# A decoder block: the last context chunk of a batch split between the next tile's turns, its load ahead of the piece fetches, and three batches of the second norm moved into the last tile

## The diff under test

The fourth context chunk (index DC - 1) of the next batch is no longer split at the end of a batch's third tile, but in its fourth tile, by ScalarE and VectorE behind the turns w,n,0 and w,n,1. In the third tile SyncE issues first all stores of pieces, then the loads of parts 3 to 5 of the next batch, then the piece fetches; part 6 is loaded in the fourth tile, ahead of its pieces. Of the second norm, the aggregation of the first three batches moves to the end of tile 14, their roots to ScalarE ahead of tile 15, and their normalisation to VectorE in tile 15, between the low parts of the turns; the routing keeps the fourth batch.

```diff
                 def pieces(first, last):
                     for g in range(first, last):
                         store(g)
-                        if g >= 2 and g - 2 + NB < first_piece[NT]:
-                            fetch(g - 2 + NB)
+                        fetch_ahead(g)
...
-                    pieces(first_piece[n], first_piece[n + 1])
                     if qt == TT - 2 and b + 1 < B:
-                        for part in range(RING, DC + RING):
+                        for g in range(first_piece[n], first_piece[n + 1]):
+                            store(g)
+                        for part in range(RING, DC + RING - 1):
                             load_next(b + 1, part)
+                        for g in range(first_piece[n], first_piece[n + 1]):
+                            fetch_ahead(g)
+                    elif qt == TT - 1 and b + 1 < B:
+                        load_next(b + 1, DC + RING - 1)
+                        pieces(first_piece[n], first_piece[n + 1])
+                    else:
+                        pieces(first_piece[n], first_piece[n + 1])
...                     # ScalarE, tile(n)
                     hi_turned(("w", n, 0))
                     hi_turned(("w", n, 1))
+                    if qt == TT - 1 and b + 1 < B:
+                        hi_context(b + 1, DC - 1)
...
                     if qt == TT - 2 and b + 1 < B:
-                        for c in range(1, DC):
+                        for c in range(1, DC - 1):
                             hi_context(b + 1, c)
...
-                for n in range(NT):
+                for n in range(NT - 1):
                     tile(n)
+                for b in range(B - 1):
+                    root_x2(act, b)
+                tile(NT - 1)
...                     # VectorE, tile(n)
                     lo_turned(("w", n, 0))
                     lo_turned(("w", n, 1))
+                    if qt == TT - 1 and b + 1 < B:
+                        lo_context(b + 1, DC - 1)
+                    if n == NT - 1:
+                        normalise_x2(dve, 0)
...
+                    if n == NT - 1:
+                        normalise_x2(dve, 1)
                     lo_turned(("w", n, 3))
+                    if n == NT - 1:
+                        normalise_x2(dve, 2)
...
                     if qt == TT - 2 and b + 1 < B:
-                        for c in range(DC):
+                        for c in range(DC - 1):
                             lo_context(b + 1, c)
...
+                    if n == NT - 2:
+                        for k in range(B - 1):
+                            aggregate_x2(dve, k)
...                     # routing, ScalarE
-            for b in range(B):
-                x2_root(act, b)
+            x2_root(act, B - 1)
...                     # routing, VectorE
-            for b in range(B):
-                x2_aggregate(dve, b)
-            x2_normalise(dve, 0)
+            x2_aggregate(dve, B - 1)
+            x2_normalise(dve, B - 1)
...
             for b in range(B):
-                if b + 1 < B:
-                    x2_normalise(dve, b + 1)
                 for c in range(DC):
```

More of the change, by code:

```diff
@@ L717, in layer_norm, with cross_attention @@
     return gather, aggregate, root_and_scale if by_scalar else root, normalise, normed
-def cross_attention(nc, sem, rows, x1_norm, ctxT, ctx_rows, mask, w_experts, w_split, split_steps, gather_x2):
+def cross_attention(nc, sem, rows, x1_norm, ctxT, ctx_rows, mask, w_experts, w_split, split_steps, x2_norm):
     with ExitStack() as ctx:
@@ L728, in cross_attention @@
         _, aggregate, root, normalise, normed = x1_norm
+        gather_x2, aggregate_x2, root_x2, normalise_x2, _ = x2_norm
         RING = 3
@@ L865, in store, with fetch_ahead @@
                     sp.dma_start(in_memory(g)[1], piece[:, g % NB, :, :].bitcast(F32)).then_inc(piece_out[g % NB], 16)
+                def fetch_ahead(g):
+                    if g >= 2 and g - 2 + NB < first_piece[NT]:
+                        fetch(g - 2 + NB)
                 def pieces(first, last):
@@ L2114, in decoder_block @@
         x2_norm = layer_norm(nc, sem, ctx, rows, "norm2")
-        cross_attention(nc, sem, rows, x1_norm, ctxT, ctx_rows, mask, w_experts, w_split, split_steps, x2_norm[0])
+        cross_attention(nc, sem, rows, x1_norm, ctxT, ctx_rows, mask, w_experts, w_split, split_steps, x2_norm)
         experts(nc, sem, rows, x2_norm, w_experts, w_split, gate_wT, expert_bias, out)
```

## The computation

```python
# B, T, D = 4, 512, 512; 1601 context rows; 16 experts of width 256, 4 per token
x = layernorm(x + self_attention(x, Wq, Wk, Wv, Wo))          # 16 heads, causal, rope

scores = einsum('bsd,bmd->bsm', x, ctx) / sqrt(D)             # ctx: (4, 1601, 512)
scores = where(mask, scores, -1e30)
readout = einsum('bsm,bmd->bsd', softmax(scores), ctx)
x = layernorm(x + where(any(mask, axis=-1), readout, 0))      # the second norm

gate = sigmoid(x @ gate_w.T)                                  # routing: top 4 of gate + bias
x = layernorm(x + routed_experts(x, gate) + shared_expert(x))
```

## Where the time went without the edit

| what | value |
|---|---|
| time, median of 3 runs | 1492.63 us (1491.56 to 1495.46) |
| profiled execution: its own time, its span | 1484.37 us, 1482.7 us |
| TensorE matmul busy | 1312.1 us, 88% |
| VectorE, ScalarE, GpSimd busy | 839.9, 709.2, 390.8 us |
| mean granted clock of TensorE | 0.947 |
| granted clock in the 19th and 20th of 40 slices (667 to 741 us) | 8 and 7 tenths, 9 in the slices around them |
| scores of a tile and one context chunk, 12 matmuls, as at 725.89 us | 2.44 us |

### Its profile

The page is one execution under the profiler, slowest core; times in us unless marked ns, Lnnn a source line. Parts: engine busy times, 40 slices in busy tenths (PEclk is TensorE's granted clock), DMA queues, the critical chain, the costliest instruction groups (busy, mean ns, idle before and its releaser), DMA issues. The chain is left out here.

```text
span 1482.7 us, 22215 instructions
## 1 busy us (share of the span) xinstructions
PE 1312.1 (88%) x7473; PEld 1041.5 (70%) x7473; DVE 839.9 (57%) x1764; ACT 709.2 (48%) x1589; POOL 390.8 (26%) x491
## 2 busy tenths in 40 slices
PE   5899999999999858999899997896999999899960
PEld 4666676666676447888788786785788887788850
DVE  6777677676766556665666655684333333233316
ACT  4777577577747624444344533422333333233323
POOL 0234223234322320100101000102454553555420
PEclk9999999999999879999999999998999999999985
DMA  4212111112110035677667574416888999985657
GB/s 184 100 44 89 54 58 43 72 44 84 46 57 1 1 129 195 214 241 264 221 224 256 186 252 147 187 61 241 287 200 269 272 229 316 276 205 109 108 92 298
DMA packets 96907, 235.59 MB, mean 159 GB/s; under 512 B 10584, under 2 KB 47452, under 8 KB 93856
## 3 DMA queue, kind: packets, MB, share of 16 engines
q1 hardware_dynamic: 78960, 188.96, 36.4%
q0 software_dynamic: 17840, 45.22, 14.8%
HBM read 146.20 MB, written 87.95 MB: 158 GB/s over the span
## 5 line engine op out<-in xcount | busy, mean ns | idle before, releaser
L1993 PE MATMUL e_both_ps<-e_w,e_x_t 128*128 x948 | 243.8, 406 | 9.3 <-DMA e_w<-w_split 9.3
L1993 PEld LDWEIGHTS e_both_ps<-e_w,e_x_t 128*128 128x128 f32 x948 | 174.6, 191 | 46.4 <-issue 9.7
L506 PE MATMUL proj_ps<-wqkv,x_sp 128*128 128x384 f32 x768 | 172.1, 354 | 10.8 <-DVE wqkv L378 10.8
L1860 POOL DMA_INDIRECT acc_rows<-e_y,token_row x79 | 125.4, 1587 | 174.7 <-ACT e_y L1904 85.6
L1173 PE MATMUL c_score_ps<-ct,x_t 128*128 128x402 f32 x768 | 160.8, 363 | 0.0
L263 POOL TENSOR_SCALAR_AFFINE_SELECT p_t<-p_t 128x128 f32<-128x128 f32 x256 | 95.8, 387 | 218.8 <-ACT p_t L355 215.0
L1196 PE MATMUL c_out_ps<-cr,weigh_t 128*128 128x512 f32 (+1 forms) x624 | 149.8, 397 | 1.4 <-DVE weigh_t L1014 1.4
L1173 PEld LDWEIGHTS c_score_ps<-ct,x_t 128*128 128x128 f32 x768 | 142.8, 196 | 5.6 <-issue 4.5
L506 PEld LDWEIGHTS proj_ps<-wqkv,x_sp 128*128 128x128 f32 x768 | 130.5, 193 | 12.6 <-issue 11.0
L1929 DVE TENSOR_TENSOR e_x_t<-e_turn_ps,e_x_t 128x512 fp32r<-128x512 f32 x79 | 54.6, 692 | 147.0 <-ACT e_x_t L1891 131.8
L1196 PEld LDWEIGHTS c_out_ps<-cr,weigh_t 128*128 128x128 f32 (+1 forms) x624 | 115.8, 188 | 28.7 <-issue 1.7
(11 more groups left out here) (233 smaller groups left out, 2267.2 us busy)
## 6 DMA issues: line engine op xcount, KB each, us to landing
e_w<-w_split SPq DMA_DIRECT2D x15, 3072.0 KB, 12.1
w_split<-c_piece SPq DMA_DIRECT2D x96, 384.0 KB, 3.6
c_piece<-w_experts SPq DMA_DIRECT2D x96, 192.0 KB, 3.7
raw<-ctxT SPq DMA_DIRECT2D x16, 800.5 KB, 4.4
w_split<-rows SPq DMA_DIRECT2D x24, 512.0 KB, 3.5
raw<-ctx_rows SPq DMA_DIRECT2D x16, 768.0 KB, 5.3
acc_rows<-rows SPq DMA_DIRECT2D x8, 1024.0 KB, 12.0
rows<-w_experts SPq DMA_DIRECT2D x24, 256.0 KB, 2.8
```

Source lines behind the costliest of these rows:

```text
L506: mm = nc.tensor.matmul(proj_ps[:, tt, 0:GW], x_sp[:, xs, c, tt * P:(tt + 1) * P], wqkv[:, ws, c, hg * GW:(hg + 1) * GW], start=(c == 0 an ...
L1860: nc.gpsimd.indirect_dma_start(acc[m % 2], bass.IndirectOffsetOnAxis(ap=token_row[:, 1, m:m + 1], axis=0), y[:, m % YB, :], None, compute_ ...
L1993: mm = nc.tensor.matmul(both_ps[:, m % 2, :], x_t[:, m % 2, xs, c * P:(c + 1) * P], weights(slot, ws, c * GU, (c + 1) * GU), start=(c == 0 ...
```

## Expected

TensorE was taken to bound the cross attention almost without gaps; 7.8 + 2 + 1.9 = 11.7 us at best, less 2 us for a new wait, led from 1492.63 to 1483 us, range 1478 to 1490.

## Measured

| kernel | median of its runs | lowest to highest |
|---|---|---|
| before, 4 runs | 1493.97 us | 1491.56 to 1495.46 |
| changed, 4 runs | 1477.72 us | 1476.45 to 1479.25 |

The two traces differ by less than the runs: 1474.8 us of span against 1482.7.

A forecast was written before the change was run, and what follows sets the result against it.

The forecast's parts named there:

- 7.8 us of waits in the cross attention: Tiles 3, 7, 11: TensorE's three waits for softmax weights, 7.8 us, should go with the fourth context chunk behind two turns.
- 2 us of slow clock behind them: Behind tile 7's 3.29 us wait, twelve matmuls took 4.37 us against 2.44; some 2 us return if the clock doesn't fall.
- 1.9 us of the second norm: Start of routing: three batches normalised in the last tile let the logits start earlier, counted as 1.9 us net.
- The deduction: In the three last tiles of batches: 2 us taken off the 11.7 us gain for a new wait somewhere.
- the base that it started from: Whole kernel before the change: median 1492.63 us of three runs, from which the forecast gain was subtracted.
- The chunk in time for the fourth quarter of the scores: Last tiles of three batches: the moved chunk, needed about 6 us later, is ready with 1 us to spare.
- its strongest way to a slower kernel: Three tiles: ScalarE blocks on a late piece, TensorE waits 4 us or more each, clock falls; about 1497 us, slower 0.05.
- its own terms, 2.8 less 1: Start of routing: logits could start 2.8 us earlier; third batch's norm probably delays the last row's write about 1 us.
- the cadence behind the first logits would stay the same: Routing: the later batches' cadence is set by TensorE and stays, so the 1.9 us counted is kept.

## Looking back

### Why the prediction was wrong, and what of it was right

The prediction added 7.8 us of waits in the cross attention, 2 us of slow clock behind them and 1.9 us of the second norm to 11.7 us, took off 2 us, and so came from 1492.63 to 1483 us; 1477.72 us was measured. Seven executions were traced: the kernel before twice, the changed kernel twice, and one each with the norm alone, with the chunk alone, and with the piece fetches put back. "The last tiles" are those of the first three batches, tiles 3, 7 and 11 of 16. The deduction failed, and the base that it started from; the 1.9 us of the norm failed the other way.

**The main cause of the gain is the context chunk that left the head of VectorE's stream.** The prediction held that in the last tile of three batches a turn of softmax weights waits because VectorE is held by the fourth context chunk, whose load lands late. That was right. Before, VectorE stood idle 4.38 us in front of that chunk in tile 7, and TensorE 3.29 us behind it; in tiles 3 and 11 TensorE waited 1.58 and 2.95 us. With the chunk behind the first two turns all three waits are gone. In three traces with the chunk in its old place the cross attention took 362.3 us in the mean, in four with the new place 352.9: 9.4 us, against a forecast of 7.8 us of waits and 2 us of slow clock. The split comes out too: TensorE's busy time there, for the same 1736 matmuls, fell from 344.4 to 342.3 us in the mean, so 2.1 us are faster matmuls and 7.3 us are idle time that went. With this part alone the kernel took 1479.45 us where the kernel before took 1488.42 beside it (ratio 0.9924, interval 0.9896 to 0.9952).

**The chunk in time for the fourth quarter of the scores.** The prediction gave it 1 us to spare; in tile 7 the scores started 0.7 us behind the chunk's last part, and no wait of TensorE for it stands in any trace.

**The deduction of 2 us for a new wait failed.** The prediction feared one in the last tiles and took 2 us off a sum of 11.7. None came. ScalarE did wait 2.35 us for a piece whose fetch now stood behind the context loads, which the prediction named as its strongest way to a slower kernel, but TensorE turned and computed through it. Without the deduction the sum leads from 1492.63 to 1480.9 us. The 1.9 us counted for the second norm mostly stayed out too, as told below (its own terms, 2.8 less 1, give 1.8). These two errors cancel: that the forecast gain of 9.7 us lies near the traced 9.4 us is luck in these two terms, while the waits and the clock (9.8 us forecast) are not.

**The starting point failed too: the scatter was not allowed for.** Three runs within 4 us, median 1492.63, stood for the kernel before. Timed 31 times on one chip, the unchanged kernel gave 1482.20 to 1501.56 us, median 1488.42; 11 times on a second one, 1491.54; the four runs that the result was read from gave 1493.97, the highest of these medians. So the base lay 1.1 to 4.2 us above the medians of the larger sets, of the 5.3 us by which the forecast was too high; a range of 1478 to 1490 us rested on too sure a base, and 1477.72 fell 0.28 us below it. The 16 us of the first comparison (ratio 0.9889, 0.9869 to 0.9909) came down to 13 in a second one (1478.54 against 1491.54, ratio 0.9918, 0.9892 to 0.9944).

**Where the scatter shows in the traces: most of all in a stage that the change doesn't touch.** Over the seven traces the experts took 391.8 to 400.0 us, with the same instructions. Waits there in the longest (the kernel with the piece fetches put back) and then in the first trace of before (1026 to 1440 us; total us, times, longest us):

```profile
ACT e_y L1925 <- DMA acc_rows<-e_y,token_row: 24.1, 8, 5.8
PE e_down_ps L2037 <- DVE e_h_t L1962: 12.7, 6, 4.0
```

```profile
ACT e_y L1904 <- DMA acc_rows<-e_y,token_row: 13.1, 5, 4.4
PE e_down_ps L2016 <- DVE e_h_t L1941: 7.1, 4, 2.6
```

One such wait in the longer one, step by step:

```profile
1192.32 0.69 ACT L1925 ACTIVATE e_y<-e_down_ps,e_weight 128x512 f32<-128x512 f32 x1 [5.79 <-DMA acc_rows<-e_y,token_row]
...
1193.39 0.39 ACT L1932 ACTIVATE e_h_t<-e_h_ps 128x256 fp32r<-128x256 f32 x1
...
1194.98 2.50 PE L2037 MATMUL e_down_ps<-e_w,e_h_t 128*128 x5 [4.00 <-DVE e_h_t L1962]
```

ScalarE can't write a result tile until an earlier one has been added to memory; it stands idle for 5.79 us, the split of the next tile behind it comes late, TensorE loses 4.00 us, and the five matmuls after it take 2.50 us where all six of an undisturbed tile take 1.57. Between the two traces TensorE's waits of this kind grew by 5.6 us and its busy time in the stage by 2.2 us (385.9 to 388.1), which is 7.8 of the 7.9 us. ScalarE's waits for those additions differ from trace to trace, 13.1 to 24.1 us; why, no run here shows.

The mean granted clock of a run goes with its time. Of the 31 runs of the kernel before, the five above 1495 us had 0.937 to 0.941, the six below 1484 us 0.948 to 0.951. An estimate from these: 0.010 less over 1490 us is some 30 us more at half clock, which costs up to 15 us, about the distance between the two groups. In which stage the clock fell in the slowest runs is not known: none of them was traced.

**The second norm: its 2 us are real at the logits, and mostly gone behind them.** The prediction counted 1.9 us. In the four traces with the norm moved the logits (the routing's first product) start 9.6 to 9.9 us behind the last context matmul, against 11.7 to 11.9 in the three without: 2.0 us. But the shared expert's first matmul came 34.6 to 35.1 us behind in the four, and 34.9, 34.9 and 36.9 in the three. The step that failed is that the cadence behind the first logits would stay the same: the granted clock was still low when they began. The clock at the start of the routing after the change, then before (columns: stretch and its length; busy us and instructions of TensorE, weight loads, VectorE, ScalarE, GpSimd; granted clock, DMA share, GB/s):

```profile
905.00:909.00 4.00, 3.67 (x16) 3.27 (x16) 1.78 (x4) 1.23 (x3) 0.00 (x0) 0.50 0.47 102
909.00:913.00 4.00, 3.13 (x10) 2.57 (x11) 2.52 (x5) 1.94 (x4) 0.00 (x0) 0.50 0.96 292
913.00:917.00 4.00, 3.46 (x20) 2.66 (x18) 2.08 (x3) 1.70 (x4) 0.00 (x0) 0.90 1.02 395
```

```profile
915.70:919.70 4.00, 1.95 (x10) 1.98 (x11) 3.41 (x11) 1.23 (x2) 0.00 (x0) 0.50 0.59 167
919.70:923.70 4.00, 3.20 (x17) 2.62 (x17) 4.00 (x8) 1.90 (x4) 0.00 (x0) 0.77 0.96 308
923.70:927.70 4.00, 3.25 (x21) 2.52 (x19) 3.86 (x13) 2.40 (x5) 0.00 (x0) 1.00 1.05 408
```

TensorE stands idle at the change of stage (4.6 us after, 6.9 before), and its clock falls to 0.50, the lower of its two levels (1.2 against 2.4 GHz). Before, it was back at 1.00 when the first logits began at 922.19 us; after, the first two sets of three logits matmuls ran at 0.50 and took 1.62 and 1.63 us each against 0.93, and the turns between them 1.06 us against 0.60. That returns 1.4 and some 0.5 us of the 2. The low clock there isn't bound to the norm: in the second trace of the kernel before the clock was also low through the first logits, and its shared expert came at 36.9 us. With the norm alone the kernel took 1486.06 us (ratio 0.9978, interval 0.9941 to 1.0014), which the timing doesn't tell from no change, nor from 5 us.

**The order of loads and fetches** played no part: with the fetches put back ahead of the loads the cross attention took 353.1 us against 352.5, because the load waits for the split of the first chunk, which ends later than the last fetch is issued; and the load leaves at the same point of a tile before and after the change (6.27 us behind the start of its context matmuls ahead of tile 7). So the place of the split, not an earlier load, took the waits away. The timed ratio of that kernel, 0.9932 (0.9901 to 0.9963), overlaps that of the changed one; the 400.0 us of its trace in the experts is the scatter told above.

**Left open.** The traces account for 9.4 us in the cross attention and 0 to 2 us of the norm; the two timed comparisons of the changed kernel give 16 and 13 us. The rest is within the scatter of the kernel before, but that it is scatter was not settled. Two things leave room for more. Ahead of the cross attention, where no edit acts, the four traces with the chunk moved took 546.6 to 547.5 us and the three others 548.0 to 549.6; no cause is shown. And no execution of the kernel before above 1492.62 us was traced, while its 52 later runs scatter more than the 30 with the chunk in its new place (standard deviation 4.8 against 2.7 us, lowest granted clock 0.937 against 0.942): that in its slowest runs the waits of the last tiles cost more clock than in the traced ones is not excluded.

### What to carry to other kernels

When an engine takes its work in order, put a piece of work whose load is late behind the work that another engine waits for, as far back as its own deadline allows; read the deadline from the consumer's timeline (here 0.7 us were left) and the late load from the idle time in front of it. Before a difference of one per cent is forecast or read, take the unchanged kernel's scatter from many runs and two traces by stage: a base of three runs lay 1 to 4 us above the medians of larger sets here. A gain at the start of a stage, behind an idle TensorE, can be spent at the lower clock; look at the granted clock there before it is counted.

### What was not expected of the hardware

The same wait of TensorE does not always cost clock. In tile 2 of the changed kernel a wait of 1.99 us was followed by twelve matmuls in 4.00 us, while in the trace of before the same tile's wait of 1.77 us, and tile 11's of 2.95 us, were both followed by twelve in 2.45 us:

```profile
619.50 0.66 PE L1172 MATMUL c_turn_ps<-c_ident,weigh 128*128 128x128 f32 x4 [1.99 <-DVE weigh_t L1031]
...
619.91 4.00 PE L1201 MATMUL c_score_ps<-ct,x_t 128*128 128x402 f32 x12
```

```profile
821.03 0.66 PE L1144 MATMUL c_turn_ps<-c_ident,weigh 128*128 128x128 f32 x4 [2.95 <-DVE weigh_t L1014]
821.45 2.45 PE L1173 MATMUL c_score_ps<-ct,x_t 128*128 128x402 f32 x12
```

The Trainium skill says that the number of matmuls at the lower clock at a kernel's start differs between runs of one kernel (TensorE: Matmul & The Clock Gate, Part 1: The HAM clock gate). The traces show the like at a restart inside this kernel: at the start of the routing the kernel before was still at 0.50 in most of 923.7 to 927.7 us in one trace (0.59 in the mean), and at 1.00 in the other.
